# Middle passes of a four-layer graph kernel: normalised rows by groups of 32 features, and products on quarters of TensorE's array

## The chip, the core and the metric

The kernel runs on one core of a Trainium2 chip. Its engines work side by side, each with its own instruction queue, and meet at semaphores: TensorE (PE in the profile, with its weight loads as PEld), VectorE (DVE), ScalarE (ACT), GpSimd (POOL) and SyncE (SP). The metric is the device time of one execution in microseconds. Before the change it is 7671.01 us, the median of 3 runs from 7670.7 to 7675.52.

## What is computed

Four graph layers over 50000 nodes and 50000 edges. Each layer adds messages along the edges to the node features, and after each comes a layer norm:

```python
x = _layernorm(x + _L0_gnn_ref(x, edge_index, edge_attr_32, ...), axis=-1)
x = _layernorm(x + _L1_gnn_ref(x, node_vec1, src, dst, ...), axis=-1)
x = _layernorm(x + _L2_gnn_ref(x, node_vec1, src, dst, ...), axis=-1)
x = _layernorm(x + _L3_gnn_ref(x, node_vec1, ...), axis=-1)
```

A node has 160 features: 64 scalars (`NS`) and 32 vectors (`NV`) of three components. A layer first makes two products of the normalised node rows, one that stays with the node ("self", weights `W_sc0`, `W_sc1`) and one that the edges gather ("table", weights `W_l1_0`, `W_l1_1`):

```python
s0 = x0 @ W_sc0 * a * inv0
s1 = jnp.einsum('nuc,uv->nvc', x1, W_sc1) * a[:, :, None] * inv1
y0 = x0 @ W_l1_0 * a * inv0
y1 = jnp.einsum('nuc,uv->nvc', x1, W_l1_1) * a[:, :, None] * inv1
```

`a` is one number for each node (`z_node` in the kernel).

## The kernel before

Stages follow one another: `prepare`, `first_pass`, `edge_layer0`, then three times a middle pass and an edge stage (`middle_pass`, `edge_conv`), and `last_pass`. The features of a row are laid out by component: 64 scalars, then three groups of 32.

A middle pass walks over 98 quads. A quad is 512 nodes, four blocks t = 0 to 3 of 128 rows, one row on each partition. A ring of four buffers holds the source rows, statistics and normalised rows of successive quads; `node_turns` makes a loop of turns of four quads, with the first two and the last two turns written out. The order on every engine is written by hand, and each engine works at several quads at a time. In step q:

- SP loads the rows of quad q+4 (L986), once quad q has been normalised.
- VectorE runs `self_term` of quad q-2 (L1070 for blocks 0 and 1, L1075 for blocks 2 and 3), `factors` of quad q+1 (L1086, L1088), `stats` of quad q+2 (four `bn_stats`, L1099), `normalize_low` of quad q+1 (two `tensor_scalar`, L1114) and `means` of quad q+2 (four `bn_aggr`, L1124).
- ScalarE runs `messages` of quad q-2 (L1019 for blocks 2 and 3, then L1022 for blocks 0 and 1), `copy_t` of quad q (L1030, L1031), `normalize_high` of quad q+1 (two activations, L1041) and `deviation` of quad q+2 (L1051).
- TensorE runs `transposes` of quad q (L1145, L1146) and `products` of quad q-1 (L1160, L1161).
- POOL stores the self rows (L1002) and the table rows (L1007) of quad q-2.

Blocks 0 and 1 are normalised by VectorE, blocks 2 and 3 by ScalarE, into `xn`, 160 features in one run for each row. A row's transpose needs two calls, since 160 is more than 128: features 0 to 127 go to `p_ta`, features 32 to 159 to `p_tb`; ScalarE copies both to `xta` and `xtb`. A block's products are two calls: `xta` with `node_a` (128 x 256, with zeros off the blocks that belong together) gives the first 128 columns of the self and the table half, `xtb` with `node_b` (128 x 64) the last 32 of each. They land in a PSUM bank for each block (`p_o[t]`), self in columns 0 to 159 and table in 160 to 319.

Waits that tie the engines: L1070 waits for the products of its block (`o_ready`); L1019 as well, for blocks 2 and 3; L1075 waits for L1019 (`table_high`); L1022 waits for L1070 (`self_low`); the products of the next quad wait for L1022 (`table_low`) and L1075 (`self_high`); L1051 waits for L1124 (`mean_done`); L1086 waits for L1051 (`std_done`).

Of the kernel before, what the change touches and what calls it, by code (L numbers as in the profile page):

```python
# [13 lines left out]
P = 128  # L14
# [5 lines left out]
RING = 4  # L20
# [3 lines left out]
D = NS + 3 * NV  # L24
EB = 8
XW = D + 1
SPARE = PADDED
ACC_ROWS = PADDED + 2 * P
REPEAT = 1024.0
# [4 lines left out]
def need(eng, sem, value):  # L34

    if isinstance(value, int) and value <= 0:
        return
    eng.wait_ge(sem, value)  # L38
# [898 lines left out]
def middle_pass(nc, w, after, source, table, base):  # L937

    with ExitStack() as ctx:
# [8 lines left out]
        std = sb("std", [P, RING, 4])  # L948
        rstd = sb("rstd", [P, RING, 4])
        shift = sb("shift", [P, RING, 4])  # L950
        xn = sb("xn", [P, RING, 4, D])
        xta = sb("xta", [P, 2, 4 * P])
        xtb = sb("xtb", [P, 2, 4 * P])
        bout = sb("bout", [P, 2, 4, D])
        tout = sb("tout", [P, 2, 4, D])
        p_ta = [pb(f"p_ta{k}") for k in range(2)]
# [9 lines left out]
        stored = [ctx.enter_context(nc.semaphore(pre + f"stored{c}")) for c in range(2)]  # L966
        block = ctx.enter_context(nc.Block())
        z_of = lambda q, t: w["z_node"][:, bass.ds(4 * q + t, 1)]
        wa, wb = w[f"node{after + 1}_a"], w[f"node{after + 1}_b"]

        def wait_stored(eng, i, c):

# [37 lines left out]
        @block.scalar  # L1010
        def _(act):
            def messages(at):
                if at is None:
                    return
                i, c, q = at
                wait_stored(act, i, c)
                for t in (2, 3):
                    act.wait_ge(o_ready, 4 * q + t + 1)
                    nc.scalar.activation(tout[:, c % 2, t, :], p_o[t][:, D:2 * D], ACT.Copy, scale=z_of(q, t)).then_inc(table_high, 1)  # L1019
                for t in (0, 1):  # L1020
                    act.wait_ge(self_low, 2 * q + t + 1)
                    nc.scalar.activation(tout[:, c % 2, t, :], p_o[t][:, D:2 * D], ACT.Copy, scale=z_of(q, t)).then_inc(table_low, 1)  # L1022

            def copy_t(at):
                if at is None:
                    return
                i, c, q = at
                need(act, o_ready, 4 * q - 4)
                act.wait_ge(t_ready, q + 1)
                nc.scalar.copy(xta[:, c % 2, :], p_ta[c % 2][:, :])  # L1030
                nc.scalar.copy(xtb[:, c % 2, :], p_tb[c % 2][:, :]).then_inc(t_copied, 1)  # L1031

            def normalize_high(at):
                if at is None:
                    return
                i, c, q = at
                need(act, t_ready, q - 3)
                need(act, self_high, 2 * q - 6)
                act.wait_ge(factor_steps, 2 * q + 2)
                for t in (2, 3):  # L1040
                    last = nc.scalar.activation(xn[:, c, t, :], src[:, c, t, :], ACT.Identity, scale=rstd[:, c, t:t + 1],  # L1041
                                                bias=shift[:, c, t:t + 1])
                last.then_inc(high_done, 1)

            def deviation(at):
                if at is None:
                    return
                i, c, q = at
                need(act, factor_steps, 2 * q - 6)
                act.wait_ge(mean_done, q + 1)  # L1050
                nc.scalar.activation(std[:, c, :], mean[:, c, :, 1], ACT.Sqrt, bias=w["eps"][:, :]).then_inc(std_done, 1)  # L1051

            def step(i, c):
                messages(quad(i, c - 2))
                copy_t(quad(i, c))
                normalize_high(quad(i, c + 1))
                deviation(quad(i, c + 2))
            node_turns(act, step)

        @block.vector  # L1060
        def _(dve):
            def self_term(at):

                if at is None:
                    return
                i, c, q = at
                wait_stored(dve, i, c)
                for t in (0, 1):
                    dve.wait_ge(o_ready, 4 * q + t + 1)
                    nc.vector.scalar_tensor_tensor(bout[:, c % 2, t, :], p_o[t][:, 0:D], z_of(q, t), xn[:, c, t, :],  # L1070
                                                   ALU.mult, ALU.add).then_inc(self_low, 1)
                dve.wait_ge(high_done, q + 1)
                for t in (2, 3):
                    dve.wait_ge(table_high, 2 * q + t - 1)
                    nc.vector.scalar_tensor_tensor(bout[:, c % 2, t, :], p_o[t][:, 0:D], z_of(q, t), xn[:, c, t, :],  # L1075
                                                   ALU.mult, ALU.add).then_inc(self_high, 1)

            def factors(at):
# [23 lines left out]
            def normalize_low(at, ahead):  # L1102

                if ahead is not None:
                    need(dve, std_done, ahead[2] - 3)
                    need(dve, factor_steps, 2 * ahead[2] - 6)
                    dve.wait_ge(stat_steps, ahead[2] + 1)
                if at is None:
                    return
                i, c, q = at  # L1110
                need(dve, t_ready, q - 3)
                need(dve, self_low, 2 * q - 6)
                for t in (0, 1):
                    last = nc.vector.tensor_scalar(xn[:, c, t, :], src[:, c, t, :], mean[:, c, t, 0:1], rstd[:, c, t:t + 1],  # L1114
                                                   ALU.subtract, ALU.mult)
                last.then_inc(low_done, 1)

# [17 lines left out]
        @block.tensor  # L1135
        def _(pe):
            def transposes(at):
                if at is None:
                    return
                i, c, q = at  # L1140
                need(pe, t_copied, q - 1)
                pe.wait_ge(low_done, q + 1)
                pe.wait_ge(high_done, q + 1)
                for t in range(4):
                    nc.tensor.transpose(p_ta[c % 2][:, t * P:(t + 1) * P], xn[:, c, t, 0:P], w["ident"][:, :])  # L1145
                    last = nc.tensor.transpose(p_tb[c % 2][:, t * P:(t + 1) * P], xn[:, c, t, D - P:D], w["ident"][:, :])  # L1146
                last.then_inc(t_ready, 1)

            def products(at):
                if at is None:  # L1150
                    return
                i, c, q = at
                pe.wait_ge(t_copied, q + 1)
                for t in range(4):
                    if t < 2:
                        need(pe, table_low, 2 * (q - 1) + t + 1)
                    else:
                        need(pe, self_high, 2 * (q - 1) + t - 1)
                    o = p_o[t][:, 0:2 * D].rearrange("p (k c) -> p k c", k=2)
                    nc.tensor.matmul(o[:, :, 0:P], xta[:, c % 2, t * P:(t + 1) * P], wa[:, :], start=True, stop=True)  # L1160
                    nc.tensor.matmul(o[:, :, P:D], xtb[:, c % 2, t * P:(t + 1) * P], wb[:, :], start=True, stop=True).then_inc(o_ready, 1)  # L1161

            def step(i, c):
                transposes(quad(i, c))
                products(quad(i, c - 1))
            node_turns(pe, step)
# [150 lines left out]
for _l, _c in CONVS.items():  # L1317
    _ow = D + (_l == 3)
    FACTORS += [
        (f"c{_l}_out", (0, P - NV), (0, 3 * _ow), _c["factor"]),  # L1320
        (f"c{_l}_out", (P - NV, P), (0, _ow), _c["factor"] / math.sqrt(3.0)),
        (f"c{_l}_out", (P - NV, P), (_ow, 3 * _ow), _c["factor"]),
        (f"node{_l}_a", (0, P), (0, NS), _c["self_factor"] / math.sqrt(NS)),
        (f"node{_l}_a", (0, P), (NS, P), _c["self_factor"] / math.sqrt(NV)),
        (f"node{_l}_a", (0, P), (P, P + NS), 1 / math.sqrt(NS)),
        (f"node{_l}_a", (0, P), (P + NS, 2 * P), 1 / math.sqrt(NV)),
        (f"node{_l}_b", (0, P), (0, NV), _c["self_factor"] / math.sqrt(NV)),
        (f"node{_l}_b", (0, P), (NV, 2 * NV), 1 / math.sqrt(NV)),
    ]


def build(nc, dram, result):
# [5 lines left out]
    with ExitStack() as ctx:  # L1338
# [5 lines left out]
        for name, shape, dt in (("ident", [P, P], F32), ("zeros", [P, 8 * (D + 2)], F32), ("upper", [P, P], F32), ("spare4", [P, 4], I32),  # L1344
# [16 lines left out]

WEIGHTS = (["z_node", "l0_wt", "l0_w2_t", "wm_t_a", "wm_t_b", "wu2_a", "wu2_b", "u_a", "u_b", "u_bias"]
           + [f"c{l}_{m}" for l in (1, 2, 3) for m in ("fc1", "fc2", "out")]
           + [f"node{l}_{m}" for l in (1, 2, 3) for m in ("a", "b")])


def lay_out(inputs):
# [49 lines left out]
    for l, keys in names.items():  # L1417
# [10 lines left out]
        out[P - NV:, 1, :l20.shape[1]] = l20[:NV]  # L1428
        out[P - NV:, 2, :l20.shape[1]] = l20[NV:NS]
        d[f"c{l}_out"] = out.reshape(P, 3 * ow)  # L1430
        na = np.zeros((P, 2, P), np.float32)
        for k, (ws, wv) in enumerate(((sc0, sc1), (l10, l11))):
            na[:NS, k, :NS] = ws
            na[NS:NS + NV, k, NS:NS + NV] = wv
            na[NS + NV:, k, NS + NV:] = wv
        d[f"node{l}_a"] = na.reshape(P, 2 * P)
        nb = np.zeros((P, 2 * NV), np.float32)
        nb[-NV:] = np.concatenate([sc1, l11], axis=1)
        d[f"node{l}_b"] = nb
    return {k: np.ascontiguousarray(v) for k, v in d.items()}  # L1440


# [14 lines left out]
```

## Time and profile before

| | before |
|---|---|
| median of 3 runs | 7671.01 us |
| the profiled execution | 7669.84 us |
| its span, first to last instruction | 7668.2 us |
| mean granted TensorE clock | 0.915 |
| busy: PE, DVE, ACT, POOL | 6424.5, 5150.4, 3627.2, 4633.5 us |
| middle passes (pass 0: 2208 to 2604 us) | three of some 396 us |

The profile is of one execution. Busy times are sums for each engine; an engine can be busy while nothing depends on it, and idle time is followed by the name of the instruction whose end released it. L12 is line 12 of the kernel. A matmul of float32 shows as two weight loads and two matmuls. Times of matmuls are modelled at their ends and overlap, so the distance between starts tells more than the duration.

### The profile page before, as it was taken

To read this page: it belongs to the slowest core of one execution; us is meant where nothing else is said; L and a number is where in the kernel's file an instruction comes from. 1 tells how busy PE (TensorE), PEld (TensorE's weight loads), DVE (VectorE), ACT (ScalarE), POOL (GpSimd) and SP (SyncE) were. 2 spreads that over 40 slices of the span, in tenths; PEclk is the share of its full clock that TensorE was granted. 3 is DMA by queue.
4 is the path that set the end of the run, shared out by engine and by line. 5 is a ranking of instruction groups with operands and counts; after the bars stand their busy time and mean duration, and the time that the engine had idled before them with its cause. 6 is when DMAs were issued, how large, how long until landed. Compare 5 with 4: busy or idle time off the path is not lost. (4 is left out here: it accounts for less than half of the span.)

```text
span 7668.2 us, 165249 instructions
## 1 busy us (share of the span) xinstructions
PE 6424.5 (84%) x39804; PEld 5440.3 (71%) x39804; DVE 5150.4 (67%) x18465; ACT 3627.2 (47%) x10102; POOL 4633.5 (60%) x3930
## 2 busy tenths in 40 slices
PE   8899999999979888888879888888889888888800
PEld 8888888888868766666668766677678666777700
DVE  3399999999968766666668644444468544444478
ACT  3377777777768522222258522222268422222255
POOL 1255656656532488888842488888832578788811
PEclk9999999999989999989889999988989889898855
DMA  7533333333347544444457544444457544444477
GB/s 201 167 70 70 70 71 71 70 71 74 70 134 257 166 73 72 73 71 73 72 147 255 160 74 74 74 75 75 75 180 256 125 74 74 73 75 75 74 246 264
DMA packets 693264, 866.64 MB, mean 113 GB/s; under 512 B 241162, under 2 KB 481774, under 8 KB 693190
## 3 DMA queue, kind: packets, MB, share of 16 engines
q0 software_dynamic: 363776, 514.66, 34.2%
q1 hardware_dynamic: 329126, 350.82, 16.3%
q8 instruction: 29, 0.48, 0.0%
q14 instruction: 45, 0.37, 0.0%
q10 hardware_dynamic: 288, 0.33, 0.0%
HBM read 446.63 MB, written 418.76 MB: 113 GB/s over the span
## 5 line engine op out<-in xcount | busy, mean ns | idle before, releaser
L766 PE MATMUL c_p_z<-s_c_same_b,s_c_mid 128*128 128x256 f32 x3528 | 1307.9, 458 | 339.1 <-DVE s_c_mid L730 336.2
L619 POOL DMA_INDIRECT base<-s_c_out,s_c_slot x784 | 1286.9, 1641 | 275.7 <-issue 236.5
L647 ACT COPY s_c_zt<-c_p_z 128x768 f32<-128x768 f32 x588 | 470.0, 799 | 2018.2 <-PE c_p_z L767 2018.2
L608 POOL DMA_INDIRECT s_c_rows<-table,s_c_from_index x1176 | 1184.0, 1007 | 386.8 <-issue 355.5
L285 POOL DMA_INDIRECT base<-a_out,a_slot x392 | 648.9, 1655 | 636.2 <-PE a_p_xd L467 451.7
L779 PE MATMUL c_p_out<-w_c_out,s_c_zt 128*128 128x160 f32 (+3 forms) x7056 | 1001.5, 295 | 2.3 <-ACT s_c_out L658 1.7
L766 PEld LDWEIGHTS c_p_z<-s_c_same_b,s_c_mid 128*128 128x128 f32 x3528 | 626.2, 222 | 507.6 <-DVE s_c_mid L730 463.1
L779 PEld LDWEIGHTS c_p_out<-w_c_out,s_c_zt 128*128 128x128 f32 x7056 | 964.1, 204 | 2.9 <-ACT s_c_out L658 2.0
L330 ACT ACTIVATE a_prod<-a_tb,a_attr 128x160 f32<-128x160 f32 x3136 | 938.9, 418 | 18.3 <-PE a_tb L452 18.3
L767 PEld LDWEIGHTS c_p_z<-s_c_same_a,s_c_mid 128*128 128x128 f32 x3528 | 793.3, 225 | 144.8
L1160 PE MATMUL n_p_o<-w_node_a,s_n_xta 128*128 128x256 f32 x2352 | 782.4, 414 | 36.8 <-ACT s_n_tout L1022 28.4
L711 DVE TENSOR_TENSOR s_c_dv<-s_c_rows,s_c_attr 128x192 f32<-128x192 f32 x588 | 211.6, 360 | 858.2 <-DMA s_c_rows<-table,s_c_from_index 852.3
L689 DVE TENSOR_SCALAR s_c_same_a<-s_c_target_row,s_c_to_index 128x128 f32<-128x128 int32 x588 | 176.3, 300 | 905.1 <-DMA base<-s_c_out,s_c_slot 573.4
L767 PE MATMUL c_p_z<-s_c_same_a,s_c_mid 128*128 128x128 f32 x3528 | 782.5, 309 | 0.0
L619 POOL DMA_INDIRECT acc<-s_c_out,s_c_slot x392 | 627.9, 1602 | 148.1 <-issue 127.3
L1002 POOL DMA_DIRECT2D base<-s_n_bout x294 | 159.8, 543 | 833.5 <-DVE s_n_bout L1075 832.6
L756 PEld LDWEIGHTS c_p_w<-w_c_fc,s_c_hid 64*128 64x128 f32 (+1 forms) x2352 | 387.0, 196 | 266.9 <-issue 234.7
L756 PE MATMUL c_p_w<-w_c_fc,s_c_hid 64*128 64x192 f32 (+1 forms) x2352 | 562.8, 363 | 2.0 <-ACT s_c_hid L641 2.0
L271 POOL DMA_INDIRECT a_rows<-x,a_from_index x392 | 451.5, 1152 | 135.1 <-issue 82.6
L746 PE MATMUL c_p_hid<-s_c_features,w_c_fc 16*64 16x512 f32 (+1 forms) x588 | 322.4, 628 | 250.2 <-DMA s_c_features<-features 249.5
L1161 PEld LDWEIGHTS n_p_o<-w_node_b,s_n_xtb 128*128 128x128 f32 x2352 | 449.0, 191 | 61.5
L374 DVE TENSOR_TENSOR a_sum<-a_prod 128x1024 f32<-128x1024 f32 x392 | 477.4, 1218 | 4.3 <-ACT a_prod L330 4.1
(146 smaller groups left out, 15830.2 us busy)
## 6 DMA issues: line engine op xcount, KB each, us to landing
s_n_src<-base SPq DMA_DIRECT2D x392, 320.0 KB, 3.2
base<-s_n_bout POOLq DMA_DIRECT2D x294, 320.0 KB, 2.5
table<-s_n_tout POOLq DMA_DIRECT2D x294, 320.0 KB, 3.4
s_c_target_row<-dst_row SPq DMA_DIRECT2D x294, 256.0 KB, 3.2
acc<-w_zeros SPq DMA_DIRECT2D x49, 648.0 KB
s_n_agg<-acc SPq DMA_DIRECT2D x98, 324.0 KB, 3.6
f_src<-x SPq DMA_DIRECT2D x98, 322.0 KB, 3.3
base<-f_bout POOLq DMA_DIRECT2D x98, 320.0 KB, 4.0
```

The source lines that it names most:

```text
L271: pool.indirect_dma_start(rows[:, g, t, :], None, x, bass.IndirectOffsetOnAxis(ap=from_index[:, c, k % 4 + t:k % 4 + t + 1], axis=0)).then ...
L285: pool.indirect_dma_start(acc, bass.IndirectOffsetOnAxis(ap=slot[:, c, k % 4:k % 4 + 1], axis=0), out[:, k % 4, :], None, compute_op=ALU.a ...
L330: last = nc.scalar.activation(prod[:, k % 2, b, 0:D].rearrange("p (h c) -> p h c", h=5), tb[:, 0:5, b * NV:(b + 1) * NV], ACT.Copy, scale= ...
L374: nc.vector.tensor_tensor(sum4[:, :, :], prod[:, k % 2, 0:4, :], prod[:, k % 2, 4:8, :], ALU.add).then_inc(sum4_done, 1)
L608: pool.indirect_dma_start(rows[:, j, t, :], None, table, bass.IndirectOffsetOnAxis(ap=from_index[:, c, 2 * r + t:2 * r + t + 1], axis=0)). ...
L619: pool.indirect_dma_start(acc, bass.IndirectOffsetOnAxis(ap=slot[:, j % 4, t:t + 1], axis=0), out[:, j % 2, t, :], None, compute_op=ALU.ad ...
L647: nc.scalar.copy(zt[:, j % 2, :, :].rearrange("p k e -> p (k e)"), p_z[j % 2][:, 0:6 * P]).then_inc(z_copied, 1)
L756: last = nc.tensor.matmul(p_w[r][:, t * 192:(t + 1) * 192], hid[:, c, (2 * r + t) * P:(2 * r + t + 1) * P], w[pre + "fc2"][:, :], start=Tr ...
L766: nc.tensor.matmul(z, mid[:, s, 1, k, :], same_b[:, s, :], start=True, stop=False)
L767: last = nc.tensor.matmul(z[:, 0:P], mid[:, s, 0, k, :], same_a[:, s, :], start=False, stop=True)
L779: last = nc.tensor.matmul(p_out[:, t * ow:t * ow + cols], zt[:, j % 2, k, t * P:(t + 1) * P], w[pre + "out"][:, k * ow:k * ow + cols], sta ...
L1160: nc.tensor.matmul(o[:, :, 0:P], xta[:, c % 2, t * P:(t + 1) * P], wa[:, :], start=True, stop=True)
```

## The change

`xn` is kept as five groups of 32 features, each with the four blocks side by side (`[P, RING, SEGS, 4, NV]`). One group of four blocks is then one run of 128 elements, and one transpose brings it to 128 rows: 32 features of block 0, then of block 1, 2 and 3. Five transposes serve four blocks. A block's features stand on its own 32 partitions, so its products use its own quarter of the array's rows: for each group one call for each block, the weights repeated on all four quarters. The 64 scalars are groups 0 and 1, summed in PSUM; the three components are groups 2 to 4. `xtb` holds one group, a quarter of its former size, and the copy shrinks with it. VectorE's and ScalarE's instructions that read or write `xn` take it as five runs of 32 with 128 elements from one to the next. The counts of semaphores are as before; `o_ready` of each block comes with the last group. The weight arrays `node_a` and `node_b` become one array of 128 x 320 with no zeros.

```diff
+SEGS = D // NV
...
-        xn = sb("xn", [P, RING, 4, D])
+        xn = sb("xn", [P, RING, SEGS, 4, NV])
         xta = sb("xta", [P, 2, 4 * P])
-        xtb = sb("xtb", [P, 2, 4 * P])
+        xtb = sb("xtb", [P, 2, P])
...
-        wa, wb = w[f"node{after + 1}_a"], w[f"node{after + 1}_b"]
+        weight = w[f"node{after + 1}"]
+        segments = lambda ap: ap.rearrange("p (s k) -> p s k", s=SEGS)
...
-                nc.scalar.copy(xtb[:, c % 2, :], p_tb[c % 2][:, :]).then_inc(t_copied, 1)
+                nc.scalar.copy(xtb[:, c % 2, :], p_tb[c % 2][:, 0:P]).then_inc(t_copied, 1)
...
-                    last = nc.scalar.activation(xn[:, c, t, :], src[:, c, t, :], ACT.Identity, scale=rstd[:, c, t:t + 1],
+                    last = nc.scalar.activation(xn[:, c, :, t, :], segments(src[:, c, t, :]), ACT.Identity, scale=rstd[:, c, t:t + 1],
                                                 bias=shift[:, c, t:t + 1])
...
-                    nc.vector.scalar_tensor_tensor(bout[:, c % 2, t, :], p_o[t][:, 0:D], z_of(q, t), xn[:, c, t, :],
+                    nc.vector.scalar_tensor_tensor(segments(bout[:, c % 2, t, :]), segments(p_o[t][:, 0:D]), z_of(q, t), xn[:, c, :, t, :],
                                                    ALU.mult, ALU.add).then_inc(self_high, 1)
...
-                    last = nc.vector.tensor_scalar(xn[:, c, t, :], src[:, c, t, :], mean[:, c, t, 0:1], rstd[:, c, t:t + 1],
+                    last = nc.vector.tensor_scalar(xn[:, c, :, t, :], segments(src[:, c, t, :]), mean[:, c, t, 0:1], rstd[:, c, t:t + 1],
                                                    ALU.subtract, ALU.mult)
...
-                for t in range(4):
-                    nc.tensor.transpose(p_ta[c % 2][:, t * P:(t + 1) * P], xn[:, c, t, 0:P], w["ident"][:, :])
-                    last = nc.tensor.transpose(p_tb[c % 2][:, t * P:(t + 1) * P], xn[:, c, t, D - P:D], w["ident"][:, :])
+                for s in range(SEGS):
+                    part = xn[:, c, s, :, :].rearrange("p t k -> p (t k)")
+                    out = p_ta[c % 2][:, s * P:(s + 1) * P] if s < 4 else p_tb[c % 2][:, 0:P]
+                    last = nc.tensor.transpose(out, part, w["ident"][:, :])
...
-                    o = p_o[t][:, 0:2 * D].rearrange("p (k c) -> p k c", k=2)
-                    nc.tensor.matmul(o[:, :, 0:P], xta[:, c % 2, t * P:(t + 1) * P], wa[:, :], start=True, stop=True)
-                    nc.tensor.matmul(o[:, :, P:D], xtb[:, c % 2, t * P:(t + 1) * P], wb[:, :], start=True, stop=True).then_inc(o_ready, 1)
+                for s in range(SEGS):
+                    for t in range(4):
+                        rows = slice(t * NV, (t + 1) * NV)
+                        o = p_o[t][:, 0:2 * D].rearrange("p (k c) -> p k c", k=2)
+                        if s == 0:
+                            if t < 2:
+                                need(pe, table_low, 2 * (q - 1) + t + 1)
+                            else:
+                                need(pe, self_high, 2 * (q - 1) + t - 1)
+                        if s < 2:
+                            nc.tensor.matmul(o[:, :, 0:NS], xta[rows, c % 2, s * P:(s + 1) * P], weight[rows, s * P:(s + 1) * P],
+                                             start=(s == 0), stop=(s == 1))
+                        else:
+                            xt = xta[rows, c % 2, s * P:(s + 1) * P] if s < 4 else xtb[rows, c % 2, :]
+                            last = nc.tensor.matmul(o[:, :, s * NV:(s + 1) * NV], xt, weight[rows, 2 * P:2 * P + NS], start=True, stop=True)
+                        if s == SEGS - 1:
+                            last.then_inc(o_ready, 1)
```

## Rows read from the trace of the kernel before

**Rows 1.** Table of stages: length, busy us of PE, PEld, DVE, ACT, POOL, clock, DMA.

```profile
2208.00:2604.00 396.00, 366.22 (x2352) 323.12 (x2352) 333.07 (x1568) 323.31 (x883) 108.85 (x196) 0.97 0.73 244
2210.00:2232.00 22.00, 13.62 (x73) 12.10 (x73) 13.95 (x70) 12.59 (x31) 1.91 (x4) 0.67 0.47 148
2232.00:2575.00 343.00, 332.95 (x2158) 293.62 (x2157) 304.26 (x1438) 294.38 (x810) 99.36 (x179) 1.00 0.77 258
```

**Rows 2.** Waits from 2232 to 2575 us: total us, times, longest.

```profile
ACT s_n_std L1051 <- DVE s_n_mean L1124: 42.9, 90, 0.6
PEld n_p_o L1160 <- ACT s_n_tout L1022: 30.3, 88, 0.8
DVE s_n_bout L1075 <- ACT s_n_tout L1019: 27.8, 89, 0.6
...
ACT s_n_tout L1019 <- PE n_p_o L1161: 5.1, 20, 0.3
...
ACT s_n_tout L1019 <- DMA table<-s_n_tout: 0.5, 1, 0.5
```

**Rows 3.** Timeline of VectorE, one quad: start us, length us, instruction, idle before.

```profile
2451.93 0.69 DVE L1075 SCALAR_TENSOR_TENSOR s_n_bout<-n_p_o,w_z_node,s_n_xn 128x160 f32<-128x160 f32 x2 [0.20 <-ACT s_n_tout L1019]
...
2453.86 0.63 DVE L1114 TENSOR_SCALAR s_n_xn<-s_n_src,s_n_mean,s_n_rstd 128x160 f32<-128x160 f32 x2
...
2454.69 0.65 DVE L1070 SCALAR_TENSOR_TENSOR s_n_bout<-n_p_o,w_z_node,s_n_xn 128x160 f32<-128x160 f32 x2
2455.61 0.70 DVE L1075 SCALAR_TENSOR_TENSOR s_n_bout<-n_p_o,w_z_node,s_n_xn 128x160 f32<-128x160 f32 x2 [0.27 <-ACT s_n_tout L1019]
```

**Rows 4.** Timeline of ScalarE in the same quad.

```profile
2454.81 0.30 ACT L1051 ACTIVATE s_n_std<-s_n_mean,w_eps 128x4 f32<-128x4 f32 x1 [0.37 <-DVE s_n_mean L1124]
2455.08 0.70 ACT L1019 ACTIVATE s_n_tout<-n_p_o,w_z_node 128x160 f32<-128x160 f32 x2
2455.67 0.68 ACT L1022 ACTIVATE s_n_tout<-n_p_o,w_z_node 128x160 f32<-128x160 f32 x2
```

**Rows 5.** Timeline of TensorE in the same quad, products and transposes.

```profile
2452.42 0.70 PE L1160 MATMUL n_p_o<-w_node_a,s_n_xta 128*128 128x256 f32 x2 [0.17 <-ACT s_n_tout L1022]
...
2454.92 0.33 PE L1161 MATMUL n_p_o<-w_node_b,s_n_xtb 128*128 128x64 f32 x2
2455.09 0.28 PE L1145 MATMUL n_p_ta<-w_ident,s_n_xn 128*128 128x128 f32 x1
...
2455.86 0.27 PE L1146 MATMUL n_p_tb<-w_ident,s_n_xn 128*128 128x128 f32 x1
2456.11 0.48 PE L1160 MATMUL n_p_o<-w_node_a,s_n_xta 128*128 128x256 f32 x1
```

**Rows 6.** Groups by line, whole span: busy us, mean ns of one, idle before.

```profile
L722 DVE TENSOR_TENSOR s_c_mid<-s_c_pw,s_c_attr 128x384 f32<-128x384 f32 x588 | 323.1, 550 | 0.0
...
L690 DVE TENSOR_SCALAR s_c_same_b<-s_c_target_row,s_c_to_index 128x256 f32<-128x256 int32 x588 | 217.5, 370 | 0.0
...
L726 DVE TENSOR_TENSOR s_c_mid<-s_c_vw,s_c_attr 128x192 f32<-128x192 f32 x588 | 205.8, 350 | 0.0
...
L1075 DVE SCALAR_TENSOR_TENSOR s_n_bout<-n_p_o,w_z_node,s_n_xn 128x160 f32<-128x160 f32 x588 | 202.9, 382 | 100.6 <-ACT s_n_tout L1019 99.5
...
L1114 DVE TENSOR_SCALAR s_n_xn<-s_n_src,s_n_mean,s_n_rstd 128x160 f32<-128x160 f32 x588 | 187.3, 361 | 19.4 <-issue 2.9
...
L689 DVE TENSOR_SCALAR s_c_same_a<-s_c_target_row,s_c_to_index 128x128 f32<-128x128 int32 x588 | 176.3, 300 | 905.1 <-DMA base<-s_c_out,s_c_slot 573.4 <-DMA acc<-s_c_out,s_c_slot 287.0 <-DMA s_c_features<-features 39.5
...
L1256 DVE TENSOR_SCALAR s_n_nmean<-s_n_total 128x4 f32<-128x4 f32 x98 | 16.6, 170 | 3.4
```

**Rows 7.** Timeline of TensorE in the first edge stage: products on halves of the rows.

```profile
1007.34 0.38 PE L449 MATMUL a_tb<-w_l_wt,a_xd 64*128 64x256 f32 x1
1007.35 0.38 PE L450 MATMUL a_tb<-w_l_wt,a_xd 64*128 64x256 f32 x1
1007.56 0.38 PE L449 MATMUL a_tb<-w_l_wt,a_xd 64*128 64x256 f32 x1
```

**Rows 8.** Timeline at the end of pass 0: VectorE's L1075 of the last quads.

```profile
2592.09 0.91 DVE L1075 SCALAR_TENSOR_TENSOR s_n_bout<-n_p_o,w_z_node,s_n_xn 128x160 f32<-128x160 f32 x2 [0.83 <-ACT s_n_tout L1019]
...
2595.75 0.91 DVE L1075 SCALAR_TENSOR_TENSOR s_n_bout<-n_p_o,w_z_node,s_n_xn 128x160 f32<-128x160 f32 x2 [0.83 <-ACT s_n_tout L1019]
```

More of the change, by code:

```diff
@@ L1074, in self_term @@
                     dve.wait_ge(table_high, 2 * q + t - 1)
-                    nc.vector.scalar_tensor_tensor(bout[:, c % 2, t, :], p_o[t][:, 0:D], z_of(q, t), xn[:, c, t, :],
+                    nc.vector.scalar_tensor_tensor(segments(bout[:, c % 2, t, :]), segments(p_o[t][:, 0:D]), z_of(q, t), xn[:, c, :, t, :],
                                                    ALU.mult, ALU.add).then_inc(self_high, 1)
@@ L1153, in products @@
                 pe.wait_ge(t_copied, q + 1)
[L1154 to L1158, printed above, removed]
-                    o = p_o[t][:, 0:2 * D].rearrange("p (k c) -> p k c", k=2)
-                    nc.tensor.matmul(o[:, :, 0:P], xta[:, c % 2, t * P:(t + 1) * P], wa[:, :], start=True, stop=True)
-                    nc.tensor.matmul(o[:, :, P:D], xtb[:, c % 2, t * P:(t + 1) * P], wb[:, :], start=True, stop=True).then_inc(o_ready, 1)
+                for s in range(SEGS):
[15 more added lines that the diff above has]
+                            last.then_inc(o_ready, 1)
             def step(i, c):
@@ L1322 @@
         (f"c{_l}_out", (P - NV, P), (_ow, 3 * _ow), _c["factor"]),
[L1323 to L1328, printed above, removed]
+        (f"node{_l}", (0, P), (0, NS), _c["self_factor"] / math.sqrt(NS)),
+        (f"node{_l}", (0, P), (NS, P), 1 / math.sqrt(NS)),
+        (f"node{_l}", (0, P), (P, P + NS), _c["self_factor"] / math.sqrt(NS)),
+        (f"node{_l}", (0, P), (P + NS, 2 * P), 1 / math.sqrt(NS)),
+        (f"node{_l}", (0, P), (2 * P, 2 * P + NV), _c["self_factor"] / math.sqrt(NV)),
+        (f"node{_l}", (0, P), (2 * P + NV, 2 * P + NS), 1 / math.sqrt(NV)),
     ]
@@ L1363 @@
            + [f"c{l}_{m}" for l in (1, 2, 3) for m in ("fc1", "fc2", "out")]
-           + [f"node{l}_{m}" for l in (1, 2, 3) for m in ("a", "b")])
+           + [f"node{l}" for l in (1, 2, 3)])
 def lay_out(inputs):
@@ L1430, in lay_out @@
         d[f"c{l}_out"] = out.reshape(P, 3 * ow)
[L1431 to L1439, printed above, removed]
+        d[f"node{l}"] = np.tile(np.concatenate([sc0[:NV], l10[:NV], sc0[NV:], l10[NV:], sc1, l11], axis=1), (4, 1))
     return {k: np.ascontiguousarray(v) for k, v in d.items()}
```

## The prediction

> **What bounds the kernel now.** The change touches only the three middle passes, so I read them before anything else. The table of stages comes first: pass 0 is 396 us long, of which the 343 us from 2232 to 2575 are its steady part; TensorE is busy for 332.95 of those, at a granted clock of 1.00, VectorE for 304.26 and ScalarE for 294.38 [rows 1]. TensorE looks like the bound. The waits of that stretch say otherwise. ScalarE's square root (L1051) waits for VectorE's `bn_aggr` (L1124) 90 times, 42.9 us in all; VectorE's `bout` for blocks 2 and 3 (L1075) waits for ScalarE's first message (L1019) 89 times, 27.8 us; TensorE waits at the first product (L1160) for ScalarE's L1022 88 times, 30.3 us [rows 2]. Ninety quads in 343 us make 3.81 us a quad. An engine that bounds does not wait once in every quad, so no single one does: the bound is a ring of two.
>
> The timelines of one quad show the ring. VectorE starts L1075 at 2451.93 and runs without a gap through reciprocal, shift, `bn_stats`, normalise (L1114, 2453.86) and `bn_aggr` to L1070 at 2454.69; the next L1075 starts at 2455.61 after an idle 0.27 [rows 3]. ScalarE sat idle 0.37 until `bn_aggr` was done, ran L1051 from 2454.81 and L1019 from 2455.08, and L1019 released that L1075 [rows 4]. The ring is VectorE from L1075 to `bn_aggr`, ScalarE's L1051, its first L1019, and L1075 again: 2455.61 - 2451.93 = 3.68. Nothing of TensorE is in it. TensorE's products of the quad begin at 2452.42 and end at 2454.92 + 0.33 = 2455.25; block 2 is done one block (0.65) before that, at 2454.60, 0.48 before L1019 reads it at 2455.08. Then come eight transposes, 0.11 apart, and a wait until 2456.11 [rows 4, 5]. Once in a turn of four quads L1019 is put down to a product (20 times, 5.1 us [rows 2]); that is as often as the loop branches, and I count it as the branch. If it were TensorE, 5 us a pass more could be won; the range takes that in.
>
> **The change, part by part.** *Transposes*, five for eight: 8 x 0.11 = 0.88 becomes 5 x 0.11 = 0.55 us a quad [rows 5]. *Products*: eight calls become 20, each of 32 rows. A float32 call runs as two weight loads and two matmuls [rows 5], so there are 40 pairs, ten on each quarter of the rows. The trace of before has halves but no quarters: in the first edge stage L449 and L450 use the lower and the upper 64 rows, start 0.01 apart and each repeat after 0.22, so the two halves run beside each other [rows 7]. If four quarters overlap as two halves do, each quarter needs ten pairs at the 0.11 of the transposes (the row nearest to a 128-column load and a matmul of at most 128 columns), 1.1 us and some 0.27 for the last to finish, against 2.83 now. If nothing overlaps it is 40 x 0.11 = 4.4 us. I take 1.1. All four blocks are now signalled at the end of the products; at 1.4 us after their start that is still before the 2454.60 at which block 2 is done now, so ScalarE and VectorE lose nothing. TensorE's own ring through ScalarE becomes 1.1 + 0.27, then 0.59 from L1019 to L1022 and 0.44 to the next product [rows 4, 5], with 0.05 for the signal: 2.45 against the 3.68 of the other ring. So in the steady part the gain of TensorE, some 1.8 us a quad, is worth nothing. *The copy of `xtb`* shrinks to a quarter; ScalarE already idles 0.37 before L1051 [rows 4], so that is nothing too.
>
> *Normalised rows by groups of 32.* What reads or writes `xn` now steps through five runs of 32, 128 elements apart. L1075 and L1070 read it so. A two-operand instruction is known in both shapes: L726 writes runs of 32 that lie 128 apart, 192 elements in 350 ns, and L722 with runs of 64 takes 550 ns for 384, so 1.04 ns an element whatever the run [rows 6]; I call that the single rate. Cost zero. ScalarE's L1041 writes it so, off the ring. That leaves **L1114**, which is in the ring. It is a `tensor_scalar`, and those run faster: L689 needs 300 ns for 128 elements and L690 370 for 256, 0.55 ns an element, the double rate [rows 6]. L1114 does as well: L1256, four elements and no scalar by pointer, takes 170; L689 less its elements is 300 - 70 = 230, so a pointer costs some 60; two pointers and 160 elements make 170 + 120 + 88 = 378 at the double rate, 456 at the single one, and 361 is measured [rows 6]. After the change its source is one run of 160 and its destination five runs of 32. No row has a `tensor_scalar` of that kind. Bounds: 0 if the double rate stays, and 160 x (1.04 - 0.55) = 78, say 82 ns with the rounding of the two slopes, an instruction if it goes. I take the loss, because the double rate is seen only where both sides are one run, and every row with broken runs goes at the single one.
>
> The Trainium skill ("VectorE: DVE Perf Modes", What auto-detection actually checks) has a rule that speaks against the change here: a single-source float32 operation gets two per cycle only if the outermost dimensions of source and destination are both even or equal. 160 against 5 is neither; written as five by 32 on both sides it would be equal, and the rate would stay. By the rule the sum is the one below in the first case, the first rival in the other; no run here shows it yet.
>
> Two L1114 a quad make 0.165 us, all in the ring: `bn_aggr` starts later by it, and L1051, L1019 and L1075 after it, and with them the stores that POOL issues behind L1075 and L1022 and the loads that SP issues behind L1114 three quads ahead; both queues wait for the ring and nothing in it waits for them but once (a store, 0.5 us [rows 2]). Steady quads go from 3.81 to 3.97. The ring holds for about 94 of the 98 quads of a pass: 94 x 3 x 0.165 = +46.5 us.
>
> *Ends of a pass.* There the products do count. In the tail nothing is left to normalise and the chain is product, L1019, L1022, product: L1075 starts at 2592.09 and 2595.75, 3.66 apart [rows 8]. With the 2.45 from above three such steps save 1.2 each, and the last 0.3: 4 us. At the head TensorE runs at a mean clock of 0.67, and VectorE is busy 13.95 of 22 us [rows 1]; about a third of the 8 us of idle time is wait for transposes and products of the first two quads, and these halve: 2.5 us. Bounds for both together 0 and 8 us a pass; I take 6.5, 19 us for three passes.
>
> Sum: 7670 (the profiled execution: span 7668.2, 1.6 around it; the median is 7671) + 46.5 - 19 = **7697**. Three weight loads fewer at the start are below 1 us.
>
> **Rivals.** *The rate of L1114 stays.* For it: every long `tensor_scalar` of the trace has the double rate, and none shows what takes it away. Against it: none of them writes broken runs. Then only the ends count: 7670 - 19 = 7651, or 7646 with 8 us a pass. This one ends on the other side.
> *The quarters do not run abreast.* For it: the closest the trace has is two abreast, and no row has pairs closer to each other than 0.11 on one half, 0.05 over both. TensorE's ring would be 4.4 + 0.27 + 0.05 + 1.03 = 5.75, and 294 x (5.75 - 3.81) = +570, 8240. It decides from the point where the products take over 2.6 us, or 65 ns a pair, since 2.6 + 1.35 is the 3.97 of VectorE's ring. Two abreast (2.2 us) do not reach it, nor does a TensorE that falls to the lower of its clock levels, 1.2 GHz, because it is now busy 1.65 of 3.97 us: that doubles 1.1 to 2.2. It takes some 2 us a pass of the gain at the ends.
> *Broken runs cost in L1075 as well*, which the rows of L726 speak against: at the same 82 ns for two instructions 7743.
>
> **How the numbers follow.** Forecast 0.62, rate stays 0.19, not abreast 0.08, broken runs dear in L1075 0.08, something else 0.03. The forecast alone spans 7692 (ends at 8 us) to 7717 (ends worth nothing). The range reaches down to the first rival and takes a rate loss of up to 90 ns upwards: 7645 to 7725. It leaves out 0.08 for the quarters, most of the 0.08 of L1075 and little else. 0.2% is 15 us, about what a measurement of this kernel can tell from no change. Faster by more: most of the case that the rate stays, 0.15. Within: the rest of it and the low end of the forecast, 0.19. Slower: 0.66.
>
> **What would show it.** Right: L1114 at about 440 ns; quads 0.16 us longer; waits of L1051 for L1124 and of L1075 for L1019 still in every quad; TensorE busy for under half of the steady part; steps of the tail near 2.45. Wrong: L1114 at 361 (first rival); products that take over 2.6 us, with L1019 waiting for them in every quad (second); L1075 above 382 ns [rows 6]; a steady quad below 3.8, which would mean that TensorE was in the ring after all.

## The result and the profile after

The changed kernel takes 7712.5 us (median of 5, 7703.3 to 7719.0) against 7671.0 us of the kernel before: a ratio of 1.005 [1.0036, 1.0064], or +38 us (the two medians differ by 41.5). The forecast was 7697, +26; both lie on the slower side, and the time lies inside the range. The profiled execution took 7708.31 us with a span of 7706.7. In the code after, the lines of the middle pass lie one or two further on: L1116 is L1114, L1077 is L1075, L1126 is L1124, L1053 is L1051, L1021 and L1024 are L1019 and L1022; the transposes are L1149, the products L1167 (groups 0 and 1) and L1171 (groups 2 to 4).

The table of stages of the changed kernel, with the columns of [rows 1]: pass 0, its head and its steady part.

```profile
2208.00:2604.00 396.00, 382.92 (x4410) 335.27 (x4410) 349.39 (x1565) 291.10 (x878) 104.79 (x194) 0.50 0.71 240
2210.00:2232.00 22.00, 17.57 (x190) 15.17 (x190) 18.44 (x87) 14.84 (x44) 3.39 (x6) 0.50 0.53 175
2232.00:2575.00 343.00, 337.84 (x3882) 295.82 (x3884) 308.66 (x1382) 257.50 (x779) 92.78 (x172) 0.50 0.73 247
```

Two columns matter here. TensorE is busy for 337.84 of 343 us, although it has less to do. And its granted clock, 1.00 in the same stretch before, is 0.50 in the whole pass, the lower level of 1.2 GHz. The stages around the passes have the same clock as before (0.99 ahead of pass 0, 0.90 behind it).

The clock does not fall inside the pass. It is low already when the pass begins, in both kernels, while TensorE is idle. Two stretches around the head, same columns; the first pair is the kernel before, the second the changed one:

```profile
2200.00:2212.00 12.00, 0.00 (x0) 0.00 (x0) 0.00 (x0) 1.28 (x1) 1.56 (x1) 0.50 0.17 37
2220.00:2226.00 6.00, 5.65 (x25) 5.22 (x26) 2.95 (x14) 2.87 (x8) 0.00 (x0) 0.61 0.29 76
```

```profile
2200.00:2212.00 12.00, 0.00 (x0) 0.00 (x0) 3.03 (x16) 2.51 (x4) 0.00 (x0) 0.50 0.35 111
2220.00:2226.00 6.00, 5.99 (x78) 5.17 (x79) 5.42 (x25) 5.06 (x15) 2.25 (x4) 0.50 0.62 208
```

Before, it rises between 2220 and 2226 us and stays up; after, TensorE is busy for 5.99 of the same 6 us and the clock stays at 0.50.

The groups of VectorE in the steady part (2232 to 2575 us), to be read beside [rows 6]:

```profile
L1116 DVE TENSOR_SCALAR s_n_xn<-s_n_src,s_n_mean,s_n_rstd 128x160 f32<-128x160 f32 x172 | 67.6, 435 | 5.1
L1077 DVE SCALAR_TENSOR_TENSOR s_n_bout<-n_p_o,w_z_node,s_n_xn 128x160 f32<-128x160 f32 x174 | 59.5, 383 | 23.9 <-ACT s_n_tout L1021 23.9
```

L1116 went from 361 to 435 ns. L1077, which reads the same broken runs, stayed where L1075 was, at 382 to 383. The waits of the same stretch, as in [rows 2]:

```profile
ACT s_n_std L1053 <- DVE s_n_mean L1126: 79.6, 86, 1.1
PEld n_p_o L1167 <- ACT s_n_tout L1024: 37.2, 87, 0.7
DVE s_n_bout L1077 <- ACT s_n_tout L1021: 23.9, 86, 0.5
ACT s_n_tout L1021 <- issue: 5.1, 20, 0.3
```

L1053 still waits for VectorE and L1077 for L1021 in every quad: 86 quads in 343 us, where there were 90. The 20 short waits of L1021, which before were put down to a product, now stand under "issue", as a wait at the loop's branch would.

TensorE in one quad, to be read beside [rows 5]:

```profile
2451.05 1.30 PE L1167 MATMUL n_p_o<-w_node,s_n_xta 32*128 32x128 f32 x13 [0.23 <-ACT s_n_tout L1024]
...
2453.02 0.72 PE L1171 MATMUL n_p_o<-w_node,s_n_xtb 32*128 32x64 f32 x7
2453.67 1.11 PE L1149 MATMUL n_p_ta<-w_ident,s_n_xn 128*128 128x128 f32 x4
2454.58 0.42 PE L1149 MATMUL n_p_tb<-w_ident,s_n_xn 128*128 128x128 f32 x1
...
2455.04 1.30 PE L1167 MATMUL n_p_o<-w_node,s_n_xta 32*128 32x128 f32 x13
```

Forty matmuls begin at 2451.05 and end at 2453.02 + 0.72 = 2453.74: 2.69 us. Less 0.42 for the last call to finish (the length of one call here, as in the row at 2454.58) that is 2.27 us for the ten pairs of each quarter, 0.23 a pair. At 1.2 GHz the 0.11 of a pair becomes some 0.22 (the transposes here start 0.23 apart), so the four quarters do run abreast; one after another, forty would take 8.8. But with half the clock the products take nearly as long as the 2.83 us of before.

And the tail of pass 0, VectorE's last L1077 and one L1072, beside the 3.66 of [rows 8]:

```profile
2596.99 0.68 DVE L1077 SCALAR_TENSOR_TENSOR s_n_bout<-n_p_o,w_z_node,s_n_xn 128x160 f32<-128x160 f32 x2
2600.07 0.68 DVE L1072 SCALAR_TENSOR_TENSOR s_n_bout<-n_p_o,w_z_node,s_n_xn 128x160 f32<-128x160 f32 x2 [2.41 <-PE n_p_o L1171]
2600.82 0.68 DVE L1077 SCALAR_TENSOR_TENSOR s_n_bout<-n_p_o,w_z_node,s_n_xn 128x160 f32<-128x160 f32 x2
...
2604.66 0.68 DVE L1077 SCALAR_TENSOR_TENSOR s_n_bout<-n_p_o,w_z_node,s_n_xn 128x160 f32<-128x160 f32 x2
```

A step of the tail is 3.83 to 3.84 us. The forecast had 2.45.

To compare kernels I take three lengths from each trace: the *steady quad* (from the ninth quad's first `bn_aggr` to the 89th's, by 80), the *head* (first `bn_stats` to the ninth quad's `bn_aggr`) and the *tail* (start of the last `bn_aggr` to the end of the last message). Before, pass 0 has 3.821, 31.65 and 12.66 us; after, 3.978, 29.93 and 13.18. The sum of the three passes, first `bn_stats` to last message, goes from 1157.0 to 1194.2, +37.2: nearly all of the 38.5 us by which the two profiled spans differ is there.

### The profile page after: what moved, and what is told of

It is laid out like the page before. It is cut to its first block and busy times, and to the rows that moved or that the text cites. A ratio compares the mean times of both kernels' runs of the same rounds, so it can differ in the third digit from the quotient of the medians.

```text
span 7706.7 us, 177594 instructions
## 1 busy us (share of the span) xinstructions
PE 6472.7 (84%) x45978; PEld 5475.6 (71%) x45978; DVE 5200.5 (67%) x18465; ACT 3537.3 (46%) x10102; POOL 4626.5 (60%) x3930
## 5 line engine op out<-in xcount | busy, mean ns | idle before, releaser
L1167 PE MATMUL n_p_o<-w_node,s_n_xta 32*128 32x128 f32 x4704 | 442.7, 456 | 24.0 <-ACT s_n_tout L1024 22.4
L1167 PEld LDWEIGHTS n_p_o<-w_node,s_n_xta 32*128 32x128 f32 x4704 | 356.8, 317 | 131.5 <-ACT s_n_tout L1024 116.8
```

Source lines behind the costliest of these rows:

```text
L1167: nc.tensor.matmul(o[:, :, 0:NS], xta[rows, c % 2, s * P:(s + 1) * P], weight[rows, s * P:(s + 1) * P], start=(s == 0), stop=(s == 1))
```

## The experiments

Theory: L1116's lost rate costs some 45 us, and the lower clock of TensorE took the gain at the ends. Rivals: broken runs cost by themselves; or TensorE at 1.2 GHz sets the quad. The kernel before measured 7685, 7683 and 7667 us beside the three groups of runs, on different chips, so ratios are compared. Where a run adds lines, the numbers shift by a few: in the first run below L1117 is L1116, L1022 is L1021, L1073 and L1078 are L1072 and L1077, and L1172 is a product.

**The rate of L1116.** Both sides are walked as 2 x 5 x 16.

```diff
-    last = nc.vector.tensor_scalar(xn[:, c, :, t, :], segments(src[:, c, t, :]), mean[:, c, t, 0:1], ...
+    last = nc.vector.tensor_scalar(halves(xn[:, c, :, t, :]), halves(segments(src[:, c, t, :])), mean[:, c, t, 0:1], ...
# halves = lambda ap: ap.rearrange("p s (h k) -> p h s k", h=2)
```

> The changed kernel, with L1116 alone written another way: source and destination are both walked as 2 x 5 x 16 instead of one run of 160 into five runs of 32. Same elements, same work. Theory (the double rate hangs on how the two sides are described, and the 40 us come from L1116): L1116 falls from 435 to 361-375 ns, the steady quad from 3.98 to 3.82-3.85 us (TensorE's own ring at the lower clock is near 3.8, so it goes no further), time 7668-7688 us. Rival A (broken runs in the destination cost by themselves): L1116 stays near 435 ns and the time near 7712. Rival B (L1116 is off the bound now and TensorE at 1.2 GHz sets the quad): L1116 falls to 365 ns and the time stays near 7712, with the products' wait for L1024 gone.

Measured: 7703.9 us, a ratio of 1.0026 [1.0016, 1.0036]; the quad is 3.918. Groups and waits of the steady part:

```profile
L1117 DVE TENSOR_SCALAR s_n_xn<-s_n_src,s_n_mean,s_n_rstd 128x160 f32<-128x160 f32 x176 | 56.0, 360 | 5.2
```

```profile
ACT s_n_tout L1022 <- PE n_p_o L1172: 8.9, 42, 0.3
DVE s_n_bout L1073 <- PE n_p_o L1172: 3.9, 22, 0.2
```

L1117 is back at 360 ns, with runs that are now even shorter (16). So broken runs cost nothing by themselves. The Trainium skill ("VectorE: DVE Perf Modes", What auto-detection actually checks) asks for outermost dimensions that are both even or equal. With the source counted as one run of 160, since its 5 x 32 lie end to end (the profile does not show how an operand is walked), 160 against 5 gave 435 ns and 2 against 2 gave 360, so the trace agrees; 2 and 2 are both even and equal, and which of the two counted is not shown. But only half of the loss came back, and two waits are new against the changed kernel: ScalarE and VectorE wait for products. Neither the theory's number nor a rival's came out; the truth lies between the theory and rival B.

**The ring of the kernel before.** Two small instructions, whose result nobody reads, are added on VectorE ahead of each pair of L1114.

```diff
+    for k in range(2):
+        nc.vector.tensor_scalar(extra[:, c, 2 * k:2 * k + 2], rstd[:, c, 2 * k:2 * k + 2], 2.0, 1.0, ALU.mult, ALU.add)
```

> The kernel before with two added VectorE instructions of two elements a row ahead of each pair of L1114, into a scratch tile that nobody reads. TensorE, its clock and its products stay as before. The nearest rows are bn_aggr (four in some 0.4 us) and L1256 (170 ns): 0.08-0.12 us of VectorE's time each, 0.16-0.24 us a quad. Theory (VectorE and ScalarE are the ring, TensorE has slack): all of it is paid in some 94 quads of each pass, +45 to +68 us, time 7716-7739. Rival (TensorE's 2.83 us of products set the quad and VectorE has slack): under +10 us, 7671-7680.

Measured: 7725.5 us, 1.0056 [1.0042, 1.007], +40 beside its runs of before; the quad goes from 3.821 to 3.966, +0.145. Timeline of VectorE:

```profile
2452.34 0.24 DVE L1115 TENSOR_SCALAR s_n_extra<-s_n_rstd 128x2 f32<-128x2 f32 x2
2452.49 0.63 DVE L1117 TENSOR_SCALAR s_n_xn<-s_n_src,s_n_mean,s_n_rstd 128x160 f32<-128x160 f32 x2
```

L1117 is L1114 here. The pair takes 2452.49 - 2452.34 = 0.15 us, and the quad grows by all of it. They are a little cheaper than the 0.16 I gave as the least, so the +40 is below the +45 to +68 of the expectation; that 7725.5 lies in its 7716 to 7739 is owed to a chip on which the kernel before takes 7685. With TensorE's clock at 1.00, what was added to VectorE at this place was paid in full.

**The clock.** Two calls on all 128 rows, whose result nobody reads, are added to the changed kernel in each quad.

```diff
                 need(pe, t_copied, q - 1)
+                for _ in range(2):
+                    nc.tensor.matmul(p_tb[c % 2][:, P:3 * P], w["ident"][:, :], weight[:, 0:2 * P], start=True, stop=True)
```

> The changed kernel, and in each quad, ahead of the transposes, two more matmuls (ident by 128 x 256 of the weights, full array) into a part of p_tb that nobody reads: work that the reference does not have, to keep TensorE busier. By the rows of before such a call is 0.44 us at the upper clock level, so TensorE has 1.1 + 0.27 + 0.55 + 0.87 = 2.8 us a quad at 2.4 GHz and 5.6 at 1.2. Theory (the clock at 0.50 took away the gain at the ends of the passes and nothing in the steady part): the clock rises towards 1.00, the products take 1.1-1.4 us, the steady quad stays 3.97-4.00, the head and the tail of a pass get shorter by 2-5 us, time 7695-7708. Rival A (the clock stays at 0.50 all the same): TensorE becomes the bound at 5.6 us, some 8150-8200. Rival B (TensorE at 1.2 GHz sets the steady quad too): with the clock up the quad falls below 3.95 and the time below 7695.

Measured: 7711.8 us, 1.0035 [1.0021, 1.0048]. The quad is 3.960, the head 29.33, the tail 10.65. Table of stages, and VectorE at the end of pass 0:

```profile
2209.00:2606.00 397.00, 319.06 (x4802) 270.52 (x4802) 346.23 (x1568) 291.18 (x883) 104.82 (x194) 0.98 0.71 241
```

```profile
2598.72 0.68 DVE L1077 SCALAR_TENSOR_TENSOR s_n_bout<-n_p_o,w_z_node,s_n_xn 128x160 f32<-128x160 f32 x2
2601.67 0.68 DVE L1072 SCALAR_TENSOR_TENSOR s_n_bout<-n_p_o,w_z_node,s_n_xn 128x160 f32<-128x160 f32 x2 [2.27 <-DMA table<-s_n_tout]
2602.26 0.66 DVE L1077 SCALAR_TENSOR_TENSOR s_n_bout<-n_p_o,w_z_node,s_n_xn 128x160 f32<-128x160 f32 x2
...
2604.93 0.68 DVE L1077 SCALAR_TENSOR_TENSOR s_n_bout<-n_p_o,w_z_node,s_n_xn 128x160 f32<-128x160 f32 x2
```

The clock is 0.98, and the last step of the tail is 2604.93 - 2602.26 = 2.67 us. The step before it is 3.54, and there a new wait ended last: the store of table rows. The steady quad hardly moved, so the clock is not where the 0.16 us come from.

**Which calls raise the clock.** The same two calls of 256 columns, on 32 rows instead of 128.

```diff
-    nc.tensor.matmul(p_tb[c % 2][:, P:3 * P], w["ident"][:, :], weight[:, 0:2 * P], start=True, stop=True)
+    nc.tensor.matmul(p_tb[c % 2][:, P:3 * P], w["ident"][0:NV, :], weight[0:NV, 0:2 * P], start=True, stop=True)
```

> As the run that filled the clock (two added calls of 256 columns a quad on the changed kernel), but the added calls use 32 of the 128 rows instead of all, the same columns and the same length: again work that the reference does not have. Theory A (it is the use of 32 rows at a time that left TensorE at 0.50; the added calls raised the clock because they use all rows): the clock stays at 0.50, TensorE needs 2.7 + 1.1 + 1.75 = 5.5 us a quad and sets it, 3.98 becomes 5.3-5.8, time 8050-8250. Theory B (it was the pauses of TensorE between products, whatever rows the calls use): the clock rises to about 1.00 as with the full calls, quad 3.96-3.98, time 7700-7715.

Measured: 8105.5 us, 1.0573 [1.0552, 1.0594], the quad 5.393. Table of stages:

```profile
2209.00:2606.00 397.00, 395.12 (x3583) 309.29 (x3583) 265.73 (x1187) 221.37 (x661) 77.84 (x144) 0.50 0.53 180
```

TensorE is recorded busy for 395.12 of 397 us, and the clock stays at 0.50. With calls of the same columns on all rows it was 0.98. So it was not the pauses: the added calls on 32 rows left the clock down, and those on 128 rows brought it up. The changed kernel's own five transposes a quad use 128 rows too and did not raise it. What in the calls makes the difference is not shown further.

**Both mended.** The even walk and the added calls together.

> The changed kernel with both: L1116 walked as 2 x 5 x 16 on both sides, and the two added matmuls a quad that hold TensorE's clock. The even walk alone brought L1116 to 361 ns but the quad only from 3.98 to 3.92; the filling alone brought the clock to 1.00, the tail from 13.2 to 10.7 us and the quad only to 3.96. Theory (two separate causes: L1116 costs 0.14 us a quad on VectorE's ring, the lower clock costs the ends of the passes and puts TensorE at 3.92 once VectorE is faster): together the steady quad returns to 3.80-3.85 as before, the ends keep 4-5 us a pass, time 10-25 us below the kernel before in the same runs. Rival (the broken layout costs something else in the steady part): the quad stays at 3.90 or above, time 5-20 us above the kernel before.

Measured: 7665.8 us, 0.9977 [0.9968, 0.9986], 18 us below the kernel before. The quad is 3.815, against 3.821 before, and the waits show the old ring in it (L1054 and L1127 are L1051 and L1124 of the kernel before, L1078 and L1022 are L1075 and L1019):

```profile
ACT s_n_std L1054 <- DVE s_n_mean L1127: 71.2, 90, 1.0
...
DVE s_n_bout L1078 <- ACT s_n_tout L1022: 26.5, 87, 0.6
ACT s_n_tout L1022 <- issue: 5.1, 20, 0.3
```

No wait for a product is left, and some 17 us of what is won lie at the ends of the passes.

**The changed kernel again**, on the chip of these runs.

> The changed kernel unaltered, on the chip of these runs, so that the variants can be set against it. Its ratio to the kernel before was 1.005 [1.0036, 1.0064]; the same is expected, 28-50 us above the kernel before, with the quad at 3.98-4.00 and the clock of the middle passes at 0.50.

Measured: 7720.8 us, 1.0051 [1.0037, 1.0065], quad 3.976. Its three passes sum to 1193.7 us, against 1194.2 on the first chip, though its span is 11.7 us longer: the chips differ outside the passes, so sums of passes may be set side by side. The four corners, in the sum of the three passes against the 1157.0 of before:

| | clock 0.50 | clock held near 1.00 by the added calls |
|---|---|---|
| L1116 at 435 ns | +37.2 (the change) | +23.9 (added calls) |
| L1116 at 360 ns | +19.3 (even walk) | -18.5 (both) |

The rate costs 23.9 + 18.5 = 42.4 us at the upper level and 37.2 - 19.3 = 17.9 at the lower one, where TensorE takes over the bound. The clock costs 13.3 us as long as VectorE is slow, and 37.8 once it isn't; what the added calls may themselves take is contained in the right column, so both are least values.

**Taking L1114 out of the ring**, in the kernel before: `bn_aggr` goes ahead of it, with its waits on instructions of their own.

```diff
-                normalize_low(quad(i, c + 1), quad(i, c + 2))
                 means(quad(i, c + 2))
+                normalize_low(quad(i, c + 1))
```

> The kernel before with one thing moved: VectorE computes the four bn_aggr (L1124) ahead of the two L1114 instead of behind them, so that ScalarE's L1051 can start 0.6 us earlier; three waits in front of them stand on instructions of their own, 0.1-0.2 us. Theory (the ring is L1075 to bn_aggr on VectorE, then L1051 and L1019): L1114 leaves the ring, which shrinks from 3.68 to about 3.1 us; what bounds next is VectorE's own work, 304 us of 343 or 3.4 us a quad, or TensorE with ScalarE, 2.83 + 0.6 + 0.44 = 3.75 if blocks are not handed over one by one; time 7560-7660, the wait of L1051 for L1124 under 0.2 us. Rival (TensorE and ScalarE already set 3.8 us): within 10 us of 7671.

Measured: 7649.5 us, 0.9956 [0.9943, 0.997]; the quad is 3.705. The waits of the steady part:

```profile
ACT s_n_tout L1019 <- PE n_p_o L1163: 22.7, 91, 0.3
PEld n_p_o L1162 <- ACT s_n_tout L1022: 20.0, 87, 0.9
DVE s_n_bout L1075 <- ACT s_n_tout L1019: 4.3, 24, 0.3
```

L1051's wait for `bn_aggr` is gone, as the theory said, and now L1019 waits for a product 91 times. Behind VectorE's 3.82 us stood TensorE's ring of 3.7, so the move alone won little. This is where the change has its worth: the same move on the changed kernel with the even walk, at either clock level.

> The changed kernel with the even walk and with the four bn_aggr ahead of the two L1116, as in the run that moved them in the kernel before (there: quad 3.71, 36 us gained). TensorE is left at its 1.2 GHz. Theory (at that level TensorE and ScalarE make a ring of 3.83-3.92 us a quad, the 3.83 being the step of the tail): the quad is 3.83-3.92 all the same, time 5-20 us above the kernel before. Rival (VectorE's ring still set the 3.92 of the even walk): the quad falls to 3.5-3.7, time 35-90 us below the kernel before.

Measured without added calls: 7691.2 us, 1.0012 [1.0003, 1.0021]; the quad is 3.878 at a clock of 0.50, and L1022 waits for products in every quad:

```profile
ACT s_n_tout L1022 <- PE n_p_o L1174: 50.0, 88, 0.7
```

> All three on the changed kernel: even walk, two added matmuls a quad for the clock, bn_aggr ahead of L1116. Theory (no engine pair left above VectorE's own work): TensorE's ring is some 2.7 us, the step that the tail showed with the clock up; VectorE has 304 us of work in 343, 3.4 us a quad; the quad comes to 3.45-3.6, the ends keep 4-5 us a pass, time 80-125 us below the kernel before, faster than both kernels. Rival (ScalarE, 2.9-3.4 us a quad, or the loads and stores take over): quad 3.65-3.8, 20-60 us below the kernel before.

Measured with two added calls: 7578.1 us, 0.9864 [0.9849, 0.9879], 105 us below the kernel before and faster than both kernels. The quad is 3.512.

> The fastest variant so far (even walk, bn_aggr ahead of L1116, filled clock; 0.9864 of the kernel before) with one added call of 256 columns a quad instead of two. Theory (the filling is worth only the clock that it holds, and TensorE has slack at 2.4 GHz): if one call holds the clock, the quad stays 3.50-3.56 or a little less and the ratio 0.985-0.988. Rival (one call is not enough): the clock of the middle passes falls to 0.50 and the time to that of the run without added calls, ratio 1.000-1.003, quad 3.88.

Measured with one: 7568.3 us, 0.9875 [0.9858, 0.9891], where the kernel before took 7666.6. The clock is 0.94 from 2209 to 2606 us, where two calls gave 0.95, and the quad is 3.518; the two can't be told apart. Table of stages with two calls, inside the steady part:

```profile
2240.00:2540.00 300.00, 291.34 (x4178) 233.84 (x4175) 284.33 (x1370) 260.40 (x770) 92.45 (x172) 0.99 0.83 281
```

VectorE is busy for 284.33 of 300 us, which points to its own work as the bound now. TensorE, recorded busy for 291.34, is not it: with one added call fewer the quad is no shorter. No run tests VectorE's share itself.

## Why the prediction was right and where it failed

*The bound.* VectorE's and ScalarE's ring, with TensorE outside it, held: the two small instructions were paid to the last 0.01 us, and in the run with both mended the faster products left the steady quad at 3.815 against 3.821. What the prediction did not see is how near the next bound was: with the move of `bn_aggr` the quad stopped at 3.705 on waits for products, and TensorE's own step in the tail of before is 3.66 [rows 8].

*L1116.* Foretold at about 440 ns, measured 435. The term of 46.5 us measured 42.4 at the upper clock level: 0.145 us a quad (3.960 against 3.815) instead of 0.165, since the instructions follow each other 0.355 us apart where it was 0.278 (0.077 for each, against the 0.082 of the estimate). Broken runs in L1077 cost nothing, as forecast: the third rival falls.

*Four quarters abreast.* Right, and the second rival falls. Its limit of 2.6 us (65 ns for each of forty pairs) leaves out the last call's finish, and so counted the products took 2.27, or 57 ns a pair, close to the 2.2 foretold for the lower clock level. (2.6 + 1.35 makes 3.95, a little under the 3.97 of the text.) In the steady part L1021 waits for no product, and with L1116 slow the clock made 0.018 us of the quad. "TensorE busy for under half of the steady part" was wrong: 337.84 of 343.

*The ends of a pass.* This is the step that failed. The forecast was 6.5 us a pass, 4 in the tail and 2.5 at the head. The head gave most of its share: 31.65 to 29.93, 32.43 to 29.91, 31.79 to 30.00, 2.0 on the mean. The tail got longer, 12.66 to 13.18. The forecast took the products' 1.1 us from rows at 2.4 GHz, although the change made TensorE's work of another kind, and put a lower clock aside as "some 2 us a pass of the gain". By its own terms more goes: with 2.2 for the products a step of the tail is 2.2 + 1.35 = 3.55, only 0.1 less than before, so nearly all of the 4 us in the tail. The trace has less still. The last step holds these rows of TensorE and ScalarE:

```profile
2601.43 1.21 PE L1167 MATMUL n_p_o<-w_node,s_n_xta 32*128 32x128 f32 x13 [1.24 <-ACT s_n_tout L1024]
...
2603.38 0.65 PE L1171 MATMUL n_p_o<-w_node,s_n_xtb 32*128 32x64 f32 x7
```

```profile
2600.33 0.68 ACT L1021 ACTIVATE s_n_tout<-n_p_o,w_z_node 128x160 f32<-128x160 f32 x2 [1.86 <-PE n_p_o L1171]
2600.89 0.68 ACT L1024 ACTIVATE s_n_tout<-n_p_o,w_z_node 128x160 f32<-128x160 f32 x2
2604.16 0.68 ACT L1021 ACTIVATE s_n_tout<-n_p_o,w_z_node 128x160 f32<-128x160 f32 x2 [2.58 <-PE n_p_o L1171]
```

From L1021 to L1024 it is 0.56 us, then 0.54 to the products, 2.60 for them and 0.13 to the next L1021: 3.83. The reason that the forecast gave, a TensorE that falls to the lower level because it is less busy, is not what happened either: it was at 0.50 when pass 0 began, was recorded busy for 382.92 of its 396 us, and stayed there. With the clock held and L1116 at its old rate, the passes came out 18.5 us shorter where the forecast had 19 for the ends, but otherwise shared: about 2 a pass in the tail (a step of 2.67 where 2.45 was forecast, and a store that now waits its turn), 3 to 4.6 at the head, the rest in the steady quads.

*The sum.* Forecast +46.5 - 19 = +27.5; measured in the passes +37.2. As the change stands, the steady quads cost 41.7 us and the ends give back 4.5: 6.0 at the heads, less 1.5 lost in the tails. So the gain at the ends was forecast 14.5 too large and the loss in the steady quads some 5 too large; the two errors partly cancel, which is luck, and the forecast ends 10 us low in the passes. With the clock held the change measures +23.9; the clock adds 13.3, of which 4 lie in the steady quads (3.978 against 3.960), 7 in the tails and 2 in the heads.

*Rivals.* That the rate of L1114 stays did not come true as the change stands; with both sides walked as 2 x 5 x 16 it does. Even so the first rival's 7651 would not have come: the clock leaves that version at 1.0026 and not 0.9974.

## What to carry to other kernels

An instruction with one source can lose its double rate when only one of its two sides is split; look at how both are walked, and split the other side alike before paying (435 ns became 360 here). Products on part of the rows can run abreast and still win nothing if the granted clock stays at its lower level; cost them at either level, and read that column of the profile first. Two near rings need two changes at once: the move of `bn_aggr` alone won 34 us, mending the change alone 18, both together 105, with added calls that serve the clock alone.

## What was not expected of the hardware

The granted clock stood at 0.50 through whole passes in which TensorE was recorded busy for 338 of 343 and, with calls on 32 rows added, for 395 of 397; added calls of the same columns on 128 rows held it at 0.98. In the kernel with calls on 128 rows more work for TensorE made the kernel faster: with even walk and early `bn_aggr`, 1.0012 without added calls and 0.9864 with two. And a `tensor_scalar` of 160 elements ran as fast with runs of 16 on both sides (360 ns) as with one run (361).
